# One score tile in sixteen takes its maximum by way of ScalarE and GpSimd

**Profiler page.** How to read it: one execution, slowest core, us unless ns; L and a number is a source line. 1 busy time by engine, 2 the same in 40 slices (tenths; PEclk the granted TensorE clock), 3 DMA queues, 4 the chain that set the end, 5 groups by cost and what they waited for, 6 DMA issues and landing times.

```text
span 3592.9 us, 81867 instructions
## 1 busy us (share of the span) xinstructions
PE 3428.8 (95%) x29136; PEld 1792.7 (50%) x29136; DVE 3282.3 (91%) x6289; ACT 2628.0 (73%) x4874; POOL 676.0 (19%) x383
## 2 busy tenths in 40 slices
PE   7999799999999999999999999999999995999996
PEld 5666444444444444444444444444444444878785
DVE  8999699999999999999999999999999953788785
ACT  2333268888888888888888888888888883555653
POOL 6888500000000000000000000000000002455554
PEclk9999789999999999999999999999999997999998
DMA  4444501211111211111121111112111102122110
GB/s 143 140 132 126 140 3 23 39 26 23 24 25 23 33 32 24 23 24 23 24 40 25 24 23 25 23 25 40 24 23 24 23 14 75 43 65 70 49 59 24
DMA packets 91916, 159.12 MB, mean 44 GB/s; under 512 B 18569, under 2 KB 54665, under 8 KB 85121
## 3 DMA queue, kind: packets, MB, share of 16 engines
q1 hardware_dynamic: 91520, 153.86, 19.4%
HBM read 93.01 MB, written 60.82 MB: 43 GB/s over the span
## 4 chain that ended last, share of the span: by engine, by line
PE 74%; issue 7%; POOL 6%; DVE 4%; POOLq 3%; ACT 3%; DVEq 2%; DMA 1%; SPq 0%; ACTq 0%
PE psum L678 31%; PE psum L656 21%; PE psum L665 19%; PE psum L593 3%; POOLq L1329 3%; POOL parts L1334 1%; POOL r_cos L1330 1%; POOL r_sin L1328 1%; POOL x_in L1338 1%; DVE stats L1170 1%; DVE psum L1229 1%; ACT xn L931 1%; ACT z L931 1%; DVEq L1168 1%; DVEq L1260 1%
## 5 line engine op out<-in xcount | busy, mean ns | idle before, releaser
L1106 DVE TENSOR_REDUCE max_part<-psum 128x1 f32<-128x512 f32 x4096 | 2474.4, 834 | 25.4 <-PE psum L656 25.0
L877 ACT ACTIVATE probs<-psum 128x512 f32<-128x512 f32 x4096 | 2154.6, 597 | 322.2 <-PE psum L665 317.3
L656 PE MATMUL psum<-k_stk,q_stk 48*128 48x512 f32 x4096 | 1493.0, 456 | 33.5 <-DMA k_stk<-scratch_k 22.2
L665 PE MATMUL psum<-q_stk,k_stk 50*128 50x512 f32 x4096 | 1458.4, 450 | 0.0
L678 PE MATMUL psum<-probs,v_head 128*32 128x340 f32 (+3 forms) x16384 | 1206.8, 389 | 0.1
L656 PEld LDWEIGHTS psum<-k_stk,q_stk 48*128 48x128 f32 x4096 | 659.2, 187 | 566.3 <-issue 415.2
L665 PEld LDWEIGHTS psum<-q_stk,k_stk 50*128 50x128 f32 x4096 | 650.2, 185 | 433.5 <-ACT probs L877 385.1
L678 PEld LDWEIGHTS psum<-probs,v_head 128*32 128x32 f32 x16384 | 376.7, 108 | 462.3 <-issue 439.8
L1368 POOL COPY v_head<-v_all 128x512 f32 (+1 forms) x32 | 19.6, 614 | 2337.7 <-ACT o_head L805 2337.7
L805 ACT ACTIVATE parts<-r_cos 128x512 fp32r<-128x512 f32 x64 | 40.1, 626 | 247.7 <-POOL r_cos L1330 247.7
L960 ACT ACTIVATE q<-psum,col 128x512 f32<-128x512 f32 x64 | 44.2, 690 | 134.3 <-PE psum L593 134.3
(11 more groups left out here) (152 smaller groups left out, 3405.1 us busy)
## 6 DMA issues: line engine op xcount, KB each, us to landing
q_stk<-scratch_q SPq DMA_DIRECT2D x192, 128.0 KB, 4.3
k_stk<-scratch_k SPq DMA_DIRECT2D x192, 128.0 KB, 7.6
scratch_q<-parts SPq DMA_DIRECT2D x32, 512.0 KB, 3.6
scratch_k<-parts SPq DMA_DIRECT2D x32, 512.0 KB, 4.1
scratch_o<-o_head SPq DMA_DIRECT2D x256, 34.0 KB
x_in<-in_x SPq DMA_DIRECT2D x16, 512.0 KB, 3.9
scratch_x<-x_in SPq DMA_DIRECT2D x16, 512.0 KB, 2.9
a_raw<-scratch_o SPq DMA_DIRECT2D x32, 256.0 KB
```

What stands on the lines that cost most here:

```text
L656: mm(psum[:, NST + n % NMX, :], q_stk[buffer(u)][rows, q0:q0 + P].bitcast(F32R), k_stk[buffer(u)][rows, k0:k0 + 512].bitcast(F32R), start= ...
L665: mm(psum[:, n % NST, :], k_stk[buffer(j)][rows, kt * P:(kt + 1) * P].bitcast(F32R), q_stk[buffer(j)][rows, q0:q0 + 512].bitcast(F32R), st ...
L877: nc.scalar.activation(probs[kt % NP][:, c * 512:(c + 1) * 512], psum[:, n % NST, :], ACT.Exp, scale=HD ** -0.5).then_inc(st_free[n % NST], 1)
L1106: v.tensor_reduce(max_part[g_off % 3][:, row, chunk:chunk + 1], psum[:, NST + n % NMX, :], AX.X, ALU.max)\
```

**Starting point.**

| | before |
|---|---|
| median of 3 runs (lowest to highest) | 3603.99 us (3597.79 to 3604.12) |
| the profiled execution: time, span | 3594.74 us, 3592.9 us |
| PE busy | 3428.8 us, 95% |
| DVE (VectorE) busy | 3282.3 us, 91% |
| ACT (ScalarE) busy | 2628.0 us, 73% |
| POOL (GpSimd) busy | 676.0 us, 19% |
| mean granted TensorE clock | 0.974 |

**Task.**

```python
x = L0_attn_x
xn = _layernorm(x, axis=-1)
x = x + _L0_attn_ref(xn, ...) + _L0_ffn_ref(xn, ...)
xn = _layernorm(x, axis=-1)
x = x + _L1_attn_ref(xn, ...) + _L1_ffn_ref(xn, ...)

def _L0_attn_ref(x, w_qkv, w_out, b_out):
    ...
    scores = jnp.einsum('bhqd,bhkd->bhqk', q, k) / jnp.sqrt(jnp.asarray(hd, x.dtype))
    attn = jax.nn.softmax(scores, axis=-1)
    out = jnp.einsum('bhqk,bhkd->bhqd', attn, v)
    ...
```

**Patch.** In each unit, the tiles 1, 5, 9 and 13 (from unit 1 tile 6 on) have their slot 1 handled in another way: ScalarE copies the 128x512 scores from PSUM to SBUF, and GpSimd folds the 512 columns to 64 by three steps of pairwise maxima, max(a, b) = min(max(a - b, 0), FLOAT_MAX) + b, with three instructions and three drains a step. VectorE reads the four folded pieces of a unit (4 x 64 columns) in one reduction, before the unit's maxima are combined. The combination moves from tile 0 of the next unit to tile 1. GpSimd's copy of the values moves from the start of an even unit to the middle of the odd one before.

```diff
+        def is_copied(g_off, tile, c):
+            return tile % 4 == 1 and c == 1 and (g_off > 1 or (g_off == 1 and tile >= AHEAD))
...
+            def copy_scores(turn, u, tile, c):
+                n = max_number(u, tile, c)
+                if u > 2 or (u == 2 and tile // 4 >= 4 - FIRST_FOLDS):
+                    act.wait_ge(mx_folded, fold_count(turn, u - 1, tile))
+                act.wait_ge(mx_full[n % NMX], max_count(turn, n) + 1)
+                copy(mx_copy[tile // 4][:, :], psum[:, NST + n % NMX, :]).then_inc(mx_free[n % NMX], 1)
...
                     for c in range(4):
                         exponentials(turn, j, kt, c)
+                        u, tile = max_tile(j, kt)
+                        if exists(turn, u) and is_copied(u, tile, c):
+                            copy_scores(turn, u, tile, c)
...
+            def folded_maxima(turn, g_off):
+                i0 = 4 - FIRST_FOLDS if g_off == 1 else 0
+                dve.wait_ge(mx_folded, fold_count(turn, g_off, KT - 1))
+                row = KT // 2 * max_head(1)
+                chunk = max_chunk(1, 1)
+                v.tensor_reduce(max_part[g_off % 3][:, row + 2 * i0:row + KT // 2:2, chunk], mx_fold[g_off % 2][:, i0:4, :],
+                                AX.X, ALU.max).then_inc(folds_read, 1)
...
                 for c in range(4):
-                    maxima(turn, g_off, tile, c)
-                    if tile == 0 and g_off > 0:
+                    if not is_copied(g_off, tile, c):
+                        maxima(turn, g_off, tile, c)
+                    if tile == 0 and c == 3 and g_off > 1:
+                        folded_maxima(turn, g_off - 1)
+                    if tile == 1 and g_off > 0:
                         shift_rows(turn, g_off - 1, c)
...
+            def fold(dst, src, width):
+                g_.tensor_tensor(mx_half[:, 0:width], src[:, 0:width], src[:, width:2 * width], ALU.subtract)
+                pool.drain()
+                g_.tensor_scalar(mx_half[:, 0:width], mx_half[:, 0:width], FLOAT_MAX, 0.0, ALU.min, ALU.max)
+                pool.drain()
+                last = g_.tensor_tensor(dst, mx_half[:, 0:width], src[:, width:2 * width], ALU.add)
+                pool.drain()
+                return last
+
+            def fold_scores(turn, u, tile, c):
+                n, src = max_number(u, tile, c), mx_copy[tile // 4]
+                pool.wait_ge(mx_free[n % NMX], max_count(turn, n) + (1 + OPEN))
+                fold(src[:, 0:256], src, 256)
+                fold(src[:, 0:128], src, 128)
+                if u > 2:
+                    pool.wait_ge(folds_read, turn * PERIOD + (u - 2))
+                fold(mx_fold[u % 2][:, tile // 4, :], src, FOLD).then_inc(mx_folded, 1)
```

More of the change, by code:

```diff
@@ L34 @@
 RSQRT_SEED = 0x5F3759DF
+FLOAT_MAX = 3.4028234663852886e38
 OPEN, OPEN_DMA = 1, 16
@@ L112, in build @@
         neg_t = [sb(f"neg_t{j}", [P, 32]) for j in range(NOUT)]
+        FOLD = 64
+        mx_copy = [sb(f"mx_copy{i}", [P, 512]) for i in range(4)]
+        mx_half = sb("mx_half", [P, 256])
+        mx_fold = [sb(f"mx_fold{i}", [P, 4, FOLD]) for i in range(2)]
         attn.close()
@@ L194, in build @@
         mx_full, mx_free = sems("mx_full", NMX), sems("mx_free", NMX)
+        mx_folded, folds_read = sem("mx_folded"), sem("folds_read")
         pv_done = sems("pv_done", NP)
@@ L321, in build @@
         AHEAD = 6
+        FIRST_FOLDS = 2
         def max_tile(g_off, s):
@@ L371, in max_count, with fold_count @@
             return turn * (PERIOD * 4 * KT // NMX) + n // NMX
+        def is_copied(g_off, tile, c):
+            return tile % 4 == 1 and c == 1 and (g_off > 1 or (g_off == 1 and tile >= AHEAD))
+        def fold_count(turn, g_off, tile):
+            return turn * (PERIOD * 4) + (4 * (g_off - 2) + tile // 4 + 1 + FIRST_FOLDS)
         def exists(turn, j):
@@ L1116, in shift_rows @@
                         dve.wait_ge(mx_free[n % NMX], max_count(turn, n) + (1 + OPEN))
+                    if g_off > 0:
+                        dve.wait_ge(folds_read, turn * PERIOD + g_off)
                     last = v.tensor_reduce(neg_max[:, :], max_part[g_off % 3][:, :, :], AX.X, ALU.max, negate=True)
@@ L1363, in _, with copy_values @@
             pool.drain().then_inc(ones_set, 1)
-            def unit(turn, j):
[L1366 to L1369, removed]
+            def fold(dst, src, width):
[14 more added lines that the diff above has]
+                fold(mx_fold[u % 2][:, tile // 4, :], src, FOLD).then_inc(mx_folded, 1)
+            def copy_values(turn, j):
+                if j > 0:
+                    pool.wait_ge(po_free[j % 3], turn * (PERIOD // 3) + (j // 3 + OPEN))
+                g_.tensor_copy(v_head[buffer(j)][:, :, :, 0:HD],
+                               v_all[:, bass.ds(turn * PERIOD + j, 2), :, :]).then_inc(v_ready, 1)
+            def unit(turn, j):
+                for kt in range(KT):
+                    u, tile = max_tile(j, kt)
+                    if exists(turn, u) and is_copied(u, tile, 1):
+                        fold_scores(turn, u, tile, 1)
+                    if kt == KT // 2 and j % 2 and exists(turn, j + 1):
+                        copy_values(turn, j + 1)
             for n, name in enumerate(weight_shapes):
@@ L1375, in _ @@
                                  ALU.subtract).then_inc(weights_split, 1)
+            copy_values(0, 0)
             run_units(pool, unit)
```

**Effect.** Faster: a run takes 0.66% less time than it did.

The changed kernel takes 3577.7 us (median of 4 runs, 3573.2 to 3580.01), the kernel before on the same chip 3601.14 us (4 runs). The ratio is 0.9934, 95% interval 0.9916 to 0.9951: faster by 0.66%, about 23 us. The profiled execution of the changed kernel was the slowest of its four, with 3580.01 us and a span of 3577.9 us, and that of the kernel before, with 3594.74 us, was faster than its four, so the two traces differ by only 15.0 us.

The account below looks back on a forecast made before the run. The prediction took VectorE's maxima (39.0 us a unit) to bind, just above the TensorE and ScalarE round (38.2 us). Some 0.65 us a unit over some 62 units gave 3604 - 40 = 3564 us, range 3505 to 3612 us.

Parts of the forecast that it names:

- the round of TensorE and ScalarE: In the attention, ScalarE waits for a score and TensorE for a score bank: 38.2 us a unit, with or without VectorE.
- VectorE binds before: In the attention, VectorE's maxima set the old unit: 0.610 us a slot, 39.0 us a unit, idle only 4.6 us in 400.
- one repeat of 4.78 us: Two attention tiles in the old timeline, taken as the TensorE and ScalarE limit of 38.2 us a unit.
- ScalarE's gaps take the copies in: In the attention, four copies of about 0.53 us, 2.1 us a unit, fit nearly whole into ScalarE's 5.0 us idle.
- GpSimd folds in time: In the attention, GpSimd is almost idle, so its folding should be ready in time; no size given.
- what comes back a unit: In the attention, the gain per unit once VectorE stops binding: some 0.65 us, 40 us in all.
- the two terms: Per attention unit: from 39.0 to a little above 38.2 us, plus part of 17.0 us in 400 of weight-load waits.
- my sum: Whole kernel: 3604 us less 40 us from the attention units gives 3564 us.
- The strongest way to the other side: Copies miss ScalarE's gaps: 1.0 us a unit lost, 0.65 us back, about 3626 us; slower by over 0.2%: chance 0.16.

**Why the prediction was nearly right, and its one size was off.**

The forecast was 3564 us (3505 to 3612) and faster; measured were 3577.7 us, a gain of about 23 us instead of 40.

The main cause of the outcome is that VectorE's 64 maxima a unit, at 0.597 us from start to start, and its small instructions (some 0.4 us) filled 38.62 us, only 0.42 us more than the round of TensorE and ScalarE needs. In that round ScalarE waits for scores and TensorE for a free score bank. Taking four maxima away and adding one reduction of 0.33 us lowers VectorE's limit to about 36.6 us, far below that round, and the unit stops at the round: 38.20 us. 57 quiet units of 0.42 us are 24 us. With every maximum cut to 64 columns, so that VectorE idled 253.7 us of 400, the unit was 38.2 us all the same. So hardly more was to be had from VectorE in this loop: its mean was 38.18 us, 0.02 us less.

Point by point:

- That VectorE binds before, right. It idled 4.6 us in 400, and the moves of the change without its copies left the unit at 38.65 us and the kernel at a ratio of 1.0002.
- That the round of TensorE and ScalarE needs 38.2 us a unit with or without VectorE, read from one repeat of 4.78 us, right to 0.2%, in part by luck. The repeats about it in the same trace run from 4.7 to 5.0 us and their mean is 4.83 us, an eighth of VectorE's 38.62 us; nothing in that trace told that 4.78 us was the round's own. The run with every maximum cut to 64 columns showed it, with 4.77 us in the mean. With each exponential halved as well the unit fell to 36.9 us in a single run, so 1.3 us of the 38.2 us hang on ScalarE's exponentials.
- That ScalarE's gaps take the copies in, right. ScalarE's timeline of the changed kernel, start, length, what ran, idle before:

```profile
1501.88 0.62 ACT L820 ACTIVATE mx_copy<-psum 128x512 f32<-128x512 f32 x1
1502.36 1.12 ACT L892 ACTIVATE probs<-psum 128x512 f32<-128x512 f32 x2
1503.70 3.10 ACT L892 ACTIVATE probs<-psum 128x512 f32<-128x512 f32 x6 [0.22 <-PE psum L680]
1507.05 1.09 ACT L892 ACTIVATE probs<-psum 128x512 f32<-128x512 f32 x2 [0.25 <-PE psum L680]
1508.42 3.15 ACT L892 ACTIVATE probs<-psum 128x512 f32<-128x512 f32 x6 [0.29 <-PE psum L680]
1511.45 0.62 ACT L820 ACTIVATE mx_copy<-psum 128x512 f32<-128x512 f32 x1
```

The copy takes 0.48 us from start to start. In the two tiles that have it, the gap behind the six exponentials is gone, and the next is 0.22 us; in the two tiles without it both gaps stand, 0.25 and 0.29 us. TensorE's rhythm stays: with the copies taken out and the four maxima shortened instead, the unit is 38.20 us again.

- That GpSimd folds in time, right. GpSimd's timeline of the changed kernel, first and last step of one fold, and VectorE's instruction that reads the pieces:

```profile
1502.57 0.74 POOL L1408 TENSOR_TENSOR mx_half<-mx_copy 128x256 f32<-128x256 f32 x1 [4.36 <-ACT mx_copy L820]
...
1507.43 0.32 POOL L1412 TENSOR_TENSOR mx_fold<-mx_half,mx_copy 128x64 f32<-128x64 f32 x1
...
1510.79 0.41 DVE L1141 TENSOR_REDUCE max_part<-mx_fold 128x4 f32<-128x256 f32 x1
```

A fold takes 5.2 us of the 9.6 us between two copies, and its last piece was there 3.0 us before it was read. The Trainium skill, page "SBUF — State Buffer", section "Who interferes with whom", says that on trn2 VectorE's `tensor_reduce` never contends with GpSimd for the port pair that they share. The traces agree: a maximum lasts 680 ns in the mean with the folds beside it and 680 ns in the kernel without them.

- The term that was mis-sized is what comes back a unit: I put 0.65 us, and 0.42 us was measured. Over the 62 units that I counted, that is 14 of the 17 us by which the gain fell short; the five of them that were not quiet are another 2 us. I took 39.0 us as the unit before, by counting maxima in a window of 400 us. That window held a turn of the loop, where a unit takes 43.92 us instead of 38.62 us; that excess isn't VectorE's, and the change can't remove it. The distance from one unit's end to the next would have given 38.62 us in the same trace. I had also added a part of the 17.0 us in 400 that weight loads waited for VectorE. That wait did fall, to 1.7 us, but the 57 quiet units account for the whole gain without it; I read it as the same limit seen from TensorE's side. Nor do the two terms add up as I wrote them: the distance from 39.0 to 38.2 us is 0.8 us by itself, more than the 0.65 us that I gave for both.
- The turns of the loop stand in no term of my sum. Over the quiet unit the four turns cost 17.2 us in all before and 22.7 us after; this took back 3.8 us between the two traces, once the 0.42 us of each of these four units is counted as well. What TensorE stood without work about the same turn, first in the kernel before, then in the changed one (us in total, times, longest us):

```profile
PE psum L656 <- issue: 2.3, 1, 2.3
```

```profile
PE psum L671 <- issue: 2.3, 1, 2.3
```

That is the same. What differs is how long the granted clock of TensorE was at its lower level after the turns. Added up over the four turns, from the granted clock of stretches of 2 us like those shown further below:

| kernel | at the lower clock, us | the four turns cost, us |
|---|---|---|
| before | 17 | 17.2 |
| the moves of the change alone | 17 | 16.3 |
| every maximum over 64 columns | 20 | 18.9 |
| four maxima a unit over 64 columns, no copies | 31 | 22.7 |
| changed | 31 | 22.7 |

One turn of the changed kernel and two of the kernel before had some 7 us at the lower clock each, and each of the three cost 5.3 us. So the cost of a turn follows the time at the lower clock, and not whether VectorE paces: where VectorE had least to do, the turns cost 18.9 us. Why that time differs stays open, as each kernel has one trace. It need not come from the change: the mean clock of the changed kernel's four executions was 0.971 to 0.973, with the traced one the lowest, and that of 13 executions of the kernel before 0.971 to 0.974.

The strongest way to the other side, 1.0 us a unit of the copies landing on the round, did not come about: none of it can be seen in the unit.

**What to carry to other kernels.**

Where an engine is busy all the time, look how far the next limit lies below it before you spend work on relieving it: here four of 64 maxima were worth 2 us on VectorE and 0.42 us in the unit. Measure a loop by the distance between two like instructions in quiet repeats, and count the turns apart; an average over a window mixes in what the change can't touch. Work moved to another engine can cost next to nothing where it lands in a gap in which that engine waits anyway, and the timeline around the place shows whether there is one.

**What the runs showed of the hardware.**

At each turn of the loop TensorE stood for 2.3 to 2.7 us, and after all but one of the 20 turns in the five traces compared above its clock fell. Views of stretches of 2 us of the changed kernel: length, busy time of PE, PEld, DVE, ACT and POOL, then the granted clock, the DMA share and GB/s:

```profile
1441.00:1443.00 2.00, 1.87 (x16) 0.95 (x16) 0.42 (x1) 1.22 (x3) 1.31 (x4) 1.00 0.05 12
1443.00:1445.00 2.00, 2.00 (x14) 0.98 (x18) 2.00 (x5) 1.82 (x4) 0.32 (x1) 0.62 0.03 8
1445.00:1447.00 2.00, 2.00 (x20) 0.82 (x12) 1.49 (x4) 0.42 (x2) 0.00 (x0) 0.50 0.01 4
...
1451.00:1453.00 2.00, 2.00 (x14) 1.00 (x14) 0.99 (x3) 0.92 (x2) 0.00 (x0) 0.50 0.07 17
1453.00:1455.00 2.00, 2.00 (x28) 0.88 (x24) 0.92 (x2) 1.66 (x4) 0.73 (x1) 0.82 0.07 22
1455.00:1457.00 2.00, 2.00 (x24) 0.69 (x16) 1.90 (x4) 1.63 (x5) 1.57 (x3) 1.00 0.07 29
```

The granted clock was 0.50, the 1.2 GHz level, from within the stretch at 1443 us to within that at 1453 us, although TensorE was busy in all of it; before the drop it had stood for 2.3 us, and afterwards it was back at 2.4 GHz. In the kernel before the stretches at 0.50 ran from 1448 to 1454 us:

```profile
1446.00:1448.00 2.00, 1.14 (x10) 0.77 (x14) 0.61 (x2) 0.44 (x1) 0.00 (x0) 0.96 0.06 16
1448.00:1450.00 2.00, 2.00 (x13) 0.81 (x14) 1.28 (x3) 1.13 (x3) 0.00 (x0) 0.50 0.00 0
...
1452.00:1454.00 2.00, 2.00 (x16) 0.70 (x12) 1.08 (x2) 1.04 (x2) 0.00 (x0) 0.50 0.00 0
1454.00:1456.00 2.00, 2.00 (x22) 0.68 (x14) 1.10 (x3) 1.30 (x4) 0.00 (x0) 0.84 0.00 0
```

The turn as a whole cost 5.3 us there and 7.0 us here over a quiet unit. The first turn of the kernel before, where TensorE stood for 2.3 us too, was followed by no stretch at the lower clock, and it cost only 2.5 us. The Trainium skill, page "TensorE: Matmul & The Clock Gate", Part 1, has the clock at one of two levels, 1.2 GHz after TensorE was idle and 2.4 GHz once it has been busy; by that rule, the trace agrees, with 0.50 and 1.00 in the stretches that no change of level falls into.
